# Attention products over the whole array, with maxima and mask inside the operand, and idle products between stages

### What is the reference?

```
L0: attention, 16 heads of 8, integer mask per batch;  top-2 of 16 linear experts + 2 shared
L1: attention, 16 heads of 64 (wide);                  top-1 of 32 SwiGLU experts + shared
L2: attention, 16 heads of 8, rotary;                  attention over the tokens themselves, 4 heads of 32
                                                       with one shared key and value head, then top-2 of
                                                       8 SwiGLU experts + shared
L3: attention, 16 heads of 8, additive float mask;     top-1 of 8 experts with a hidden width of 512

scores = q @ k.T * scale  (+ mask)
out    = softmax(scores) @ v @ Wo ;  x = x + out + bias
```

### What was edited?

Queries and keys are laid out anew, one operand of 128 rows for each quarter of the heads: 32 rows of queries (or keys), 32 rows of maxima (or of constants that subtract them), and 64 rows of mask (or of its identity). Each quarter's scores are one product of 128 rows. Values are weighed by token with the probabilities as the stationary operand, in products 18 or 33 columns wide; a column of ones among the values gives the sums, and the quotients are turned before Wo. The projection of the queries moves into the block of the attention, which works in half batches by key. Constant rows are loaded from memory for three of the attentions (`load_still`), and the regions for maxima are cleared by GpSimd or VectorE. `keep_busy` puts bfloat16 products of 256 columns, whose result nobody reads, into norms, routing, gating and the key projection. `RotaryQueries` (L2) and `SharedQueries` (L2's second attention) answer to `Queries`, with the rotation shared by VectorE and GpSimd in the former. The excerpt leaves out long removed parts, which stand in the listing above.

```diff
+def keep_busy(k, pe, times, bank=7, col=0):
+    for _ in range(times):
+        pe.matmul(k.ps[:, bank, col:col + 256], k.idle[:, 0:P], k.idle[:, 0:256], start=True, stop=True)
...
+def load_still(k, sp, name, keys, rows):
+    still = keys.rearrange("p (g b n) -> p g b n", g=4, b=B)
+    for g in range(4):
+        for low, high in ((0, 32 * g), (32 * g + 32, P)):
+            if low < high:
+                src = k.dram[rows][low:high, g * S:(g + 1) * S]
+                sp.dma_start(still[low:high, g],
+                             src[:, None, :].to_broadcast([high - low, B, S])).then_inc(k.load_sem[name], 16)
+STILL = 6 * 16
...
+            else:
+                keep_busy(k, pe, 24)
             for t in range(TILES):
                 pe.wait_ge(normed.handle, normed.done + t + 1)
                 pe.transpose(k.ps[:, t // 4, (t % 4) * P:(t % 4 + 1) * P], src[:, t, :],
                              k.c["ident"]).then_inc(turned.handle, 1)
+                if not fold:
+                    keep_busy(k, pe, 1 if t < TILES - 1 else 6)
             if fold:
...
+            keep_busy(k, pe, 30)
...
+class Heads:
...
+        self.keys = operands[:, 0:4096].rearrange("p (g b n) -> p g b n", g=4, b=B)
+        self.queries = operands[:, 4096:8192].rearrange("p (g n) -> p g n", g=4)
+        self.o = k.small[:, 1024:1536].rearrange("p (r n) -> p r n", r=2)
+        self.oT = k.small[:, 1536:2048].rearrange("p (r n) -> p r n", r=2)
+        self.inv = k.small[:, 128:192].rearrange("p (r n) -> p r n", r=2)
...
+        self.v = take(576).rearrange("p (b j c) -> p b j c", b=B, j=8)
+        self.probs = take(2048).rearrange("p (r j n) -> p r j n", r=2, j=4)
+        self.per, self.heads, self.width = 4, 16, 9
...
+        return self.v[:, b, 2 * g + i, :], 18 * (2 * g + i), True, True
...
+def clear_tops(pool, queries, cleared, n):
+    for g in range(4):
+        pool.memset(queries[QUADS[g ^ 1], g, :], 0.0).then_inc(cleared.handle, 1)
+        pool.wait_ge(cleared.handle, cleared.done + n + g + 1)
+QUADS = [slice(32 * g, 32 * g + 32) for g in range(4)]
...
+            else:
+                keep_busy(k, pe, 12)
...
+            for g in (2, 3):
+                quad = QUADS[g]
+                for m in range(4):
+                    act.activation(a.keys[quad, g, :, m * SC:(m + 1) * SC],
+                                   a.kT[quad, :].rearrange("p (b s) -> p b s", b=B), ACT.Copy,
+                                   scale=c["quadmask"][quad, m:m + 1])
...
+class Queries:
...
+    def tensor(self, pe):
+        k = self.k
+        for h in range(2):
+            pe.matmul(k.ps[:, 6 + h, :], self.wq, k.xnT[:, h * 512:(h + 1) * 512], start=True,
+                      stop=True).then_inc(self.made.handle, 1)
+    def scalar(self, act):
+        for h, groups in ((0, (0, 1)), (1, range(4))):
+            self.wait(act, self.made, h + 1)
+            for g in groups:
+                quad = QUADS[g]
+                ins = act.activation(self.a.queries[quad, g, h * 512:(h + 1) * 512], self.k.ps[quad, 6 + h, :],
+                                     ACT.Identity, bias=self.bq[quad, :] if self.bq is not None else 0.0)
+            ins.then_inc(self.by_act.handle, 1)
+    def vector(self, dve):
+        self.wait(dve, self.made, 1)
+        for g in (2, 3):
+            quad = QUADS[g]
+            dst, src = self.a.queries[quad, g, 0:512], self.k.ps[quad, 6, :]
+            if self.bq is None:
+                ins = dve.tensor_copy(dst, src)
+            else:
+                ins = dve.tensor_scalar(dst, src, self.bq[quad, :], None, ALU.add)
+        ins.then_inc(self.by_dve.handle, 1)
...
         def _(pe):
             def scores_by_token(t):
-                b, tok, bank = t // 2, slice(t % 2 * P, (t % 2 + 1) * P), 4 * (t % 2)
+                q.ready(pe, t)
                 if t >= 2:
...
+                    wait(pe, topped, t - 1)
+                for at in range(4):
+                    g = at ^ 1
+                    ins = pe.matmul(k.ps[:, 2 * (t % 2) + at // 2, at % 2 * S:(at % 2 + 1) * S],
+                                    a.queries[:, g, t * P:(t + 1) * P], a.keys[:, g, t // 2, :], start=True, stop=True)
                 ins.then_inc(scored.handle, 1)
             def turn_tops(t):
                 wait(pe, topped, t + 1)
-                pe.transpose(k.ps[:, 4 * (t % 2), 256:256 + P], k.tops[:, t * P:(t + 1) * P],
+                if t >= 4:
+                    wait(pe, tkept, t - 3)
+                pe.transpose(k.ps[:, 4 + t % 4, t // 4 * P:(t // 4 + 1) * P], k.tops[:, t * P:(t + 1) * P],
                              k.c["ident"]).then_inc(turned.handle, 1)
...
+            def scores_by_key(h):
+                b = h // 2
+                if h < 2:
+                    wait(pe, topped, TILES - 1 + h)
+                else:
+                    wait(pe, expd, h - 1)
+                if h % 2 == 0:
+                    wait(pe, tkept, 2 * b + 2)
+                for n in range(2):
+                    g = h % 2 * 2 + n
+                    for i in range(2):
+                        ins = pe.matmul(k.ps[:, g, i * S:(i + 1) * S], a.keys[:, g, b, i * P:(i + 1) * P],
+                                        a.queries[:, g, b * S:(b + 1) * S], start=True, stop=True)
                 ins.then_inc(made.handle, 1)
...
+            def weigh(h):
+                b = h // 2
+                wait(pe, expd, h + 1)
+                if h % 2 == 0:
+                    if b < 2:
+                        wait(pe, tkept, 5 + b)
+                    else:
+                        wait(pe, normed, b - 1)
+                for tl in range(2):
+                    for n in range(2):
+                        for i in range(2):
+                            v, col, start, stop = a.value(b, h % 2 * 2 + n, i)
+                            at = tl * S + col
+                            ins = pe.matmul(k.ps[:, 4 + b % 2, at:at + v.shape[-1]],
+                                            a.probs[:, h % 2, 2 * n + i, tl * P:(tl + 1) * P], v, start=start, stop=stop)
+                ins.then_inc(weighed.handle, 1)
+            def turn_quotients(b):
                 wait(pe, normed, b + 1)
-                if b >= 2:
+                if b < 2:
+                    wait(pe, tkept, 7 + b)
+                else:
                     wait(pe, added, b - 1)
                 for tl in range(2):
-                    ins = pe.matmul(k.ps[:, 6 + b % 2, tl * P:(tl + 1) * P], a.oT[:, b % 2, tl * P:(tl + 1) * P], wo,
-                                    start=True, stop=True)
+                    ins = pe.transpose(k.ps[:, 6 + b % 2, tl * P:(tl + 1) * P], a.o[:, b % 2, tl * P:(tl + 1) * P],
+                                       k.c["ident"])
+                ins.then_inc(o_turned.handle, 1)
+            def project(b):
+                wait(pe, o_kept, b + 1)
+                for tl in range(2):
+                    ins = pe.matmul(k.ps[:, 6 + b % 2, S + tl * P:S + (tl + 1) * P], a.oT[:, b % 2, tl * P:(tl + 1) * P],
+                                    wo, start=True, stop=True)
                 ins.then_inc(out_made.handle, 1)
+            q.tensor(pe)
+            for name, n in still:
+                pe.wait_ge(k.load_sem[name], n)
             for t in range(TILES):
                 scores_by_token(t)
                 if t:
                     turn_tops(t - 1)
-            wait(pe, tkept, 7)
             scores_by_key(0)
             turn_tops(TILES - 1)
...
+            scores_by_key(1)
+            for h in range(TILES):
+                if h + 2 < TILES:
+                    scores_by_key(h + 2)
+                weigh(h)
+                if h >= 2:
+                    turn_quotients(h // 2 - 1) if h % 2 == 0 else project(h // 2 - 1)
+            turn_quotients(B - 1)
+            project(B - 1)
         @block.vector
         def _(dve):
+            q.vector(dve)
             for t in range(TILES):
-                bank = 4 * (t % 2)
                 wait(dve, scored, t + 1)
                 dve.tensor_reduce(tops[:, t, :, 0:a.per],
-                                  k.ps[:, bank:bank + 4, 0:256].rearrange("p g (m s) -> p g m s", m=a.per), X,
+                                  k.ps[:, 2 * (t % 2):2 * (t % 2) + 2, :].rearrange("p n (g m s) -> p (n g) m s", g=2,
+                                                                                    m=a.per), X,
                                   ALU.max).then_inc(topped.handle, 1)
             for b in range(B + 1):
                 if b < B:
-                    wait(dve, summed, b + 1)
-                    dve.reciprocal(a.inv[:, b % 2, :], k.ps[:, 4 + b % 2, 256:512]).then_inc(inverted.handle, 1)
+                    parts, inv, o = quotients(b)
+                    wait(dve, weighed, 2 * b + 2)
+                    dve.reciprocal(inv, parts[:, :, :, a.width - 1]).then_inc(inverted.handle, 1)
                     wait(dve, inverted, b + 1)
```

(233 more changed lines are left out.)

250 lines of the change are left out of this document (67 added, 183 removed).

### What does the profiler show before the change?

One profiled execution on the slowest core, in us unless ns is written; L12 is line 12 of the kernel. 1 busy time (PEld: TensorE's weight loads), 2 busy tenths in 40 slices (PEclk: granted clock), 3 DMA queues, 4 the chain that ended last, 5 costly groups with the idle time before them and its releaser, 6 DMA issues. The chain is left out here.

```text
span 648.4 us, 8769 instructions
## 1 busy us (share of the span) xinstructions
PE 460.0 (71%) x3194; PEld 317.9 (49%) x3194; DVE 329.0 (51%) x879; ACT 163.2 (25%) x357; POOL 89.1 (14%) x78
## 2 busy tenths in 40 slices
PE   0588639989994769982578578945997788631980
PEld 0345324466783469981235343533665344331980
DVE  3562648967856324443552734264667351642432
ACT  1113100035630224440114221401221113141440
POOL 1200110031432620004200200010001100023004
PEclk9999858989995779996657865776998599855895
DMA  4099100020000110003090000000000000001002
GB/s 127 0 416 449 54 0 2 0 99 0 1 2 1 33 32 2 2 3 89 1 365 37 1 1 1 1 2 1 1 0 2 0 1 1 1 8 58 3 14 84
DMA packets 7787, 30.65 MB, mean 47 GB/s; under 512 B 896, under 2 KB 5248, under 8 KB 6848
## 3 DMA queue, kind: packets, MB, share of 16 engines
q1 hardware_dynamic: 6720, 27.98, 11.1%
q0 software_dynamic: 1024, 2.10, 1.1%
HBM read 27.46 MB, written 2.62 MB: 46 GB/s over the span
## 5 line engine op out<-in xcount | busy, mean ns | idle before, releaser
L703 DVE RECIPROCAL work<-ps 128x256 f32<-128x256 f32 x16 | 28.1, 1758 | 65.1 <-PE ps L663 65.1
L697 DVE TENSOR_REDUCE tops<-ps 128x16 f32<-128x1024 f32 (+1 forms) x32 | 39.0, 1225 | 39.3 <-PE ps L630 39.3
L266 POOL TENSOR_TENSOR small<-small,consts 128x4 f32<-128x4 f32 (+1 forms) x16 | 18.9, 1186 | 227.0 <-DVE small L239 227.0
L725 ACT ACTIVATE work<-ps 128x512 f32<-128x512 f32 x64 | 33.5, 604 | 51.2 <-PE ps L652 51.2
L281 PE MATMUL ps<-consts,xn 128*128 128x128 f32 x64 | 18.5, 443 | 38.7 <-DVE xn L246 38.7
L1450 PE MATMUL ps<-work,wmoe 128*128 128x128 f32 x320 | 42.3, 275 | 0.0
L1450 PEld LDWEIGHTS ps<-work,wmoe 128*128 128x128 f32 x320 | 39.0, 192 | 0.0
L1153 DVE SCALAR_TENSOR_TENSOR x<-ps,work,x 128x128 f32<-128x128 f32 x128 | 33.7, 342 | 7.5 <-PE ps L1129 7.4
L630 PE MATMUL ps<-work 32*128 32x256 f32 x256 | 30.7, 568 | 8.8 <-ACT topsT L717 4.4
L281 PEld LDWEIGHTS ps<-consts,xn 128*128 128x128 f32 x64 | 11.0, 177 | 46.4 <-DVE xn L246 42.9
L1129 PE MATMUL ps<-wmoe,xnT 128*128 128x512 f32 x64 | 31.4, 647 | 1.4 <-PEq L1088 1.4
(11 more groups left out here) (278 smaller groups left out, 903.0 us busy)
## 6 DMA issues: line engine op xcount, KB each, us to landing
wmoe<-moe_in SPq DMA_DIRECT2D x1, 10752.0 KB, 37.2
wmoe<-moe_in SPq DMA_DIRECT2D x1, 4128.0 KB, 18.5
l1a<-l1a_in SPq DMA_DIRECT2D x1, 2113.5 KB, 10.6
wmoe<-l2f_in SPq DMA_DIRECT2D x1, 1945.0 KB, 7.8
wmoe<-moe_in SPq DMA_DIRECT2D x1, 1536.0 KB, 6.7
wmoe<-l0f_in SPq DMA_DIRECT2D x1, 1232.0 KB, 5.9
work<-sorted_in SPq DMA_DIRECT2D x2, 512.0 KB, 4.1
sorted_out<-work SPq DMA_DIRECT2D x4, 256.0 KB, 2.6
```

The lines of the kernel that those rows point to most:

```text
L697: dve.tensor_reduce(tops[:, t, :, 0:a.per], k.ps[:, bank:bank + 4, 0:256].rearrange("p g (m s) -> p g m s", m=a.per), X, ALU.max).then_inc ...
L703: dve.reciprocal(a.inv[:, b % 2, :], k.ps[:, 4 + b % 2, 256:512]).then_inc(inverted.handle, 1)
L725: act.activation(a.probs[:, b % 2, 2 * g:2 * g + 2, :], k.ps[:, g, :].rearrange("p (i n) -> p i n", i=2), ACT.Exp, scale=scale).then_inc(e ...
```

### How fast was the old version?

| | value |
|---|---|
| time, median of 3 (us) | 650.0 |
| profiled execution: its own time, and its span (us) | 650.21, 648.4 |
| mean granted TensorE clock | 0.813 |
| TensorE products, busy (us, share) | 460.0 (71%) |
| TensorE weight loads, busy | 317.9 (49%) |
| VectorE busy | 329.0 (51%) |
| ScalarE busy | 163.2 (25%) |
| GpSimd busy | 89.1 (14%) |

### Did it help?

New time over old: 1.0244, so slower.

The changed kernel takes 665.5 us (median of ten runs, 659.2 to 669.0), the kernel before 649.5 us beside it: ratio 1.0244, 95% interval 1.0209 to 1.0279. It is 2.4% slower. The profiled execution took 667.78 us, with a span of 666.0 us.

A forecast was written before the change was run, and what follows sets the result against it. The prediction took TensorE with its waits as the bound. From 650 us it added 13 (attentions about 8, work in front 3, L2's query chain 2) and took off 11 for idle products: 652 us, range 633 to 671.

The forecast's parts named there:

- That the attentions would lose: Four attentions: some 54 us each, all on the path; +8, +4, +2 and -6 against the rows, about +8 us.
- one reason given for it: Attentions: TensorE's work is all on the path, since VectorE and ScalarE have less to do per tile.
- the long query chain of L2: L2's attention: its long query chain adds 2 us.
- the way to the first attention: In front of the attentions: more loads, clearing and key copies add 3 us.
- the loss in L2: L2's attention, 52.7 us before: about 54 us after the change, entered as +4 us.
- The score products: Each attention: 32 products by token and 32 by key, about 0.45 us each, 29 us.
- The passes of the narrow products: Weighing in each attention: 128 narrow passes of about 0.11 us each at full clock.
- The prediction's strongest way to the other side: Attentions and stages behind norms: whole array holds clock 1.00, narrow passes hide weight loads; 634 us. Faster overall had 0.43.
- The weighing: Each attention: 64 narrow products, 128 passes, 14 us at full clock.
- the 11 us that the idle products were to give back behind the norms: Norms and routing: idle products double the clock, 1.8 us on each of four logit stages, dense stages start at full clock.

### Why was the prediction right in its range and wrong in its sum?

The prediction was 652 us in a range of 633 to 671, with slower the likelier side at 0.49. The kernel came out at 665.5 us, 2.4% slower: inside the wide range and on the likelier side, but 13.5 us above a forecast that was near a tie, and the reasons were half right.

**The main cause is the weighing by token.** With the weighing alone put back the kernel takes 635.7 us, against 665.5; without idle products the same step is 648.9 against 678.8. So it costs 30 us either way. (With the weighing went the turning of the quotients and the room for only one batch's probabilities; no run parts them.) The idle products return 13 us in the changed kernel (665.5 against 678.8), and 14 us when put alone into the kernel before (636.1 against 650.2). What remains of the change, scores over the whole array above all, is worth about 1 us (648.9 against 650.2). The parts add up: 30 less 13 less 1 is the 16 us that were lost.

The profiled executions, one of each kernel, show where. An attention stage runs here from the start of the norm ahead to the start of the next norm; the rest is the span less these four:

| kernel | four attention stages (us) | all the rest (us) |
|---|---|---|
| before | 233.9 | 414.5 |
| changed | 250.3 | 415.7 |
| changed, weighing put back | 217.7 | 418.2 |
| changed, without idle products | 258.7 | 418.0 |
| changed, weighing put back, without idle products | 224.4 | 421.9 |
| before, with idle products | 228.2 | 405.8 |

The weighing costs its time inside the attentions (250.3 against 217.7 us). The 1 us of the remaining change is a balance: without idle products and with the old weighing, the attention stages are 9.5 us shorter than before and the rest is 7.4 us longer, 3.6 us of that ahead of the first norm.

**That the attentions would lose was right.** The prediction gave each about 54 us, all on TensorE's path; they took 53.3, 61.2, 55.8 and 58.2, and the pattern was as forecast: more in L0, L2 and L2's second, less in L3. TensorE was the path (busy for 51.27 of L0's 53.30 us), though one reason given for it was wrong: VectorE had less to do there (15.95 instead of 19.87 us), ScalarE had more (22.06 instead of 11.75). Together the attentions lost 15.4 us where 10 were expected, the long query chain of L2 included, and the way to the first attention 3.0 where 3 were. One slip helped the forecast: it put the loss in L2 at 4 us, but 54 less the 52.7 us measured before is 1, and with that its sum would have been 649. The score products were busy for 30.6 us an attention where 29 were forecast. The passes of the narrow products cost what was said, about 0.11 us at full clock:

```profile
52.83 1.86 PE L796 MATMUL ps<-work 128*128 128x18 f32 x16
54.53 1.97 PE L779 MATMUL ps<-work 128*128 128x256 f32 x8
...
425.18 1.87 PE L796 MATMUL ps<-work 128*128 128x33 f32 x16
```

Sixteen passes take 1.70 us from their start to that of the next group, 0.106 us each. In L2's second attention (the last line) the values are 33 columns wide, and sixteen passes last 1.87 us where these last 1.86. So the columns that stream are not what costs. The Trainium skill, TensorE: Matmul & The Clock Gate, section LDWEIGHTS (loading the stationary operand), puts a weight load at the number of its columns over 1.2 ns, 107 ns for 128 columns, whatever the rows; the trace agrees at full clock with 0.106 us a pass, and at half clock it does not, where a pass takes 0.215 us (3.44 us for sixteen, below). That the load sets the pass is read from this; no run changed the loaded columns alone. The change turned the operands round: 128 columns of probabilities are loaded to stream 18 or 33 columns of values. Put back, 32 columns of values are loaded, 256 stream, and four quarters share the array: 34.0 us in place of 64.5. The Trainium skill, TensorEngine Tiling (Array Packing), section When to Use Tiling, names just this for a streaming side of 32 columns (here 18 and 33): swap the operands and tile the columns four times. The runs agree, with 635.7 against 665.5 us.

The prediction's strongest way to the other side, 634 us, needed narrow passes that hide their weight loads, and a clock of 1.00 throughout. The first did not come: the passes cost 0.106 us however few columns streamed, with loads busy for 66.7 us beside 64.5 us of products. The second did in L0 and L3, up to their tails (24 to 74 and 527 to 576 us).

**The mis-sized term in the attentions was the clock of their tail.** The weighing was put at 14 us an attention; it was busy for 16.1 (64.5 over four). Once the last scores are made, little but narrow products runs, and in all four attentions the clock fell there to 0.50. In L0:

```profile
73.41 2.21 PE L796 MATMUL ps<-work 128*128 128x18 f32 x16
75.45 0.67 PE L807 MATMUL ps<-consts,small 128*128 128x128 f32 x2
75.91 3.44 PE L796 MATMUL ps<-work 128*128 128x18 f32 x16
79.19 1.20 PE L814 MATMUL ps<-l0a,small 128*128 128x128 f32 x4
```

The last sixteen passes take 3.44 us, not 1.86; the granted clock was 0.60 from 74 to 78 us and 0.50 behind. With one idle product behind each narrow product (two passes) of the tails, it stayed at 1.00 in all four and the kernel took 659.1 us. The 64 idle products cost up to 6.9 us of their own (107 ns each, as 0.11 us apart in the trace), so an estimate for the half clock's part of the 30 us is 6 to 13 us; the rest is the passes themselves, the turning of the quotients and the waits of the half batches. How those divide was not measured.

**The step that failed is the 11 us that the idle products were to give back behind the norms.** The size was near, 13 us by the run without them. The place was wrong. The prediction had summed the attentions at full clock already and took the 11 us off on top, for stages outside them. In the profiled executions with and without idle products, 10.7 us apart, 8.4 us of the gift lie in the attention stages (250.3 against 258.7 us), where it was in the sum already, and 2.3 us in all the rest (415.7 against 418.0). Against the kernel before, all that lies outside the attentions and the way to the first was only 0.8 us shorter, not 11.

The narrow tails brought the following norms in at half clock (0.50 in the first 2.6 us and more behind all four attentions), and behind L0's the idle products ahead of the turns held these up. TensorE after L0's attention, in the changed kernel:

```profile
83.44 5.20 PE L129 MATMUL ps<-idle 128*128 128x256 bf16 x24 [0.79 <-PEq L745]
88.47 0.27 PE L281 MATMUL ps<-consts,xn 128*128 128x128 f32 x1
...
91.32 1.93 PE L1189 MATMUL ps<-wmoe,xnT 128*128 128x16 f32 x16 [0.39 <-PEq L224]
```

and in the kernel before, whose norm began at 73.26 us:

```profile
76.18 2.49 PE L281 MATMUL ps<-consts,xn 128*128 128x128 f32 x8 [3.70 <-DVE xn L246]
79.72 3.56 PE L1017 MATMUL ps<-wmoe,xnT 128*128 128x16 f32 x16 [1.05 <-PEq L226]
```

The first turn starts 5.0 us after the norm's start instead of 2.9, and the logits 7.9 us instead of 6.5; the logits then take 1.93 us instead of 3.56. What the higher clock gave, 1.6 us, went into the 1.4 us that were spent on getting it. The changed kernel's stage from this norm to the next took 62.8 us with idle products and 62.4 without. In the kernel before, where the attention ends at full clock, the same 24 idle products took 2.78 us instead of 5.20, and they made this stage 2.7 us shorter (59.7 against 62.5 us). With the tails held at full clock by idle products, the stages behind L0's attention and behind L2's second took 60.8 and 72.1 us, against 62.8 and 74.5 in the changed kernel; the one behind L3's did not gain (82.6 against 81.2).

### What carries over to other kernels?

Do not load 128 columns to stream a few: a pass took 0.106 us here with 18 streaming columns and with 33. Make the small operand the stationary one, in 32 columns beside three others, and let the long one stream; here that was worth 30 us. Measure the parts of a rewrite one at a time: a step worth 13 us hid nearly half of one that cost 30. The changed kernel with the old weighing (635.7 us) and the kernel before with idle products alone (636.1) both beat the kernel before and the changed one. Idle products paid where they filled a wait at full clock; entered at half clock 24 of them took 5.20 us instead of 2.78 and became the wait. And where a sum is made at full clock, the gain of holding that clock is in it already and must not be taken off again.

### What did the runs show that was not expected?

- TensorE's clock fell from 1.00 to 0.50 while the engine was busy without a gap. In L0 the last scores were made at 71.2 us; from then to 78 us narrow products ran, with six passes of 128 columns between them. TensorE was busy for 4.00 of 4.00 us from 70 to 74 us, at 1.00, and from 74 to 78 us, at 0.60. One idle product of 256 bfloat16 columns behind each narrow one kept it at 1.00.
- Score products of 32 rows, four beside each other, ran L2's two token halves at 0.50 in the kernel before with idle products, although TensorE was busy for 13.96 of 17.00 us in the first and 10.17 of 12.00 in the second, and the norms ahead had ended at 1.00. TensorE waited for 3.65 us before the first half and for 0.77 before the second. In L0 and L3 of the same run the same score products ran at 1.00 (busy for 13.25 of 16.00 us in L0, from 31 to 47 us); there, mask products over 128 rows stand between them. What makes the difference was not tested.
- The score products over the whole array, four in turn where four had run beside each other, cost nothing on the whole (635.7 against 636.1 us with the weighing and the idle products alike): they took the mask, the maxima and a wait per tile with them. The attention stages even took 217.7 instead of 228.2 us, and the rest 418.2 instead of 405.8: what the new operands gain in the attentions, they and their loads and copies lose outside.
